# A transformer layer on eight cores: the last tile handled apart, and a weight subtraction moved from VectorE to GpSimd

## The chip, the cores and the metric

The kernel runs on the 8 cores of one Trainium2 chip, each with 2 of the 16 sequences, without any exchange between cores. A core has TensorE (PE, matrix products), VectorE (DVE), ScalarE (ACT), GpSimd (POOL) and SyncE (SP, which here only issues transfers). Each engine works through its own queue in order and waits at semaphores. The metric is the device time of the slowest core, in microseconds (us).

## The reference, cut to what matters

```python
# x: (16, 2048, 1024); 16 query heads, 4 key/value heads of 64, causal
h = layernorm(x)
q, k, v = h @ Wq + bq, h @ Wk + bk, h @ Wv + bv
q, k = rotary(q), rotary(k)                    # concat(x1*cos - x2*sin, x1*sin - x2*cos)
ctx = softmax(causal(q @ k.T / 8)) @ v
x = x + layernorm(ctx @ Wo + bo)
# ffn: one complex matrix product, W_real and W_imag unfolded from small factors
h = layernorm(x)
x = x + layernorm(h @ Wffn + bias)             # Wffn: (1024, 1024), built from G1 and G2
```

## The kernel before, in words

A core has 32 tiles of 128 rows (16 for each sequence). A tile g goes through these steps, by the names of the plan: `st1`, `ag1`, `ep1` (VectorE, statistics of x), `r1`, `n1`, `xb` (GpSimd: reciprocal root, shift, normalised tile in bf16), `xtd` (SP: transposing transfer; the first tiles are turned by TensorE, `xp`, and copied out of PSUM by VectorE, `xc`), `qkv` (TensorE, three blocks of 512 columns), `rot` (VectorE, two products with the cosine and sine tables, L976 and L978), `rotp` (GpSimd, two subtractions, L1244, which make the rotated keys and queries), transfers that turn them (`ktd`, `qtd`), `s` (TensorE, score products, L822), the exponentials (ScalarE, L1170), `mask` (GpSimd, L1252, the diagonal block), `av` (TensorE, context products, L843), `rec` and `norm` (VectorE, division by the sum, L1019 and L1028), `ctd` (SP, turns the context), `wo` (TensorE, output projection), `we`, `st2`, `ag2`, `ep2`, `r2`, `x1` (first residual, L1067), `st3`, `ag3`, `ep3`, `r3`, `n3`, `x1b` (GpSimd, normalised tile in bf16, L1334), `x1d` (SP, turns it), `ffn` (TensorE), `fe` (VectorE, copies it out of PSUM, L1094), `st4` (L887), `ag4`, `ep4`, `r4`, `m4` (GpSimd, L1314 and L1320), `x2` (VectorE, second residual, L1119), `y` (GpSimd, adds the shift, L1327) and `yo` (SP, stores the tile).

A normalised row has a mean of zero, so the kernel subtracts the last row of a weight matrix from all others and uses the place of the last input for the bias. For the qkv weights VectorE does this (`sub`, L903) in three blocks of columns, each of three operations; TensorE waits for each block in tile 0. For the ffn weights VectorE does it too (`fsub`, L915) in four operations of 3072, 2048, 2048 and 1024 columns; the ffn product of tile 0 and its turning transfer wait for them.

Dense products (`qkv`, `wo`, `ffn`, all L736) are issued in two ways. A `d` step drives the two halves of the array's rows with 64 inputs each, each half for a block of its own if there is one (a pair), or one half alone (single). An `f` step drives all 128 rows. Score products use the halves, context products and turns all rows; between the two ways of use lies a change of mode.

The order of every engine's queue is made ahead, by `plan()`: a simulation with a duration and a priority for each step, which takes what is ready by its own clock. Its knobs (`look`, `early`, `full`) say when TensorE waits, pairs or uses all rows. The program then issues exactly this order.

## Time and profile before

| | us |
|---|---|
| median of 3 runs | 906.72 (906.62 to 950.24) |
| the profiled execution | 907.1 |
| its span, first to last instruction, slowest core (core 4) | 905.6 |
| spans of the 8 cores | 896.8 to 905.6 |
| TensorE busy | 789.8 (87%) |
| ScalarE busy | 622.0 (69%) |
| VectorE busy | 586.5 (65%) |
| GpSimd busy | 529.3 (58%) |

Times in the rows are microseconds from the start of the span. TensorE's busy time counts overlapping products once; the granted clock (PEclk) is a share of full speed, with 1.00 for 2.4 GHz and 0.50 for 1.2 GHz. In the chain of waits each row is a start, a duration and the instruction that ran or was waited for; "issue" is time in which nothing that the profile shows was waited for.

### The profile page before, as it was taken

The page shows a single profiled execution, that of the slowest core. Times are in us where ns is not written, and L with a number is a line of the kernel's source. Part 1 is how long each engine was busy: PE and PEld are TensorE (multiplying, and loading weights), DVE is VectorE, ACT ScalarE, POOL GpSimd, SP SyncE. Part 2 cuts the span into 40 slices and gives each one's busy share as a digit, 9 for nine tenths or more (in the row PEclk, how much of TensorE's full clock was granted, in tenths as well). Part 3 has the DMA queues.
Part 4 walks back from the last instruction along what each step waited for, and adds up shares of the span by engine and source line. Part 5 has one row for each costly group of instructions (what it writes and reads, how often), then busy time and mean ns, then how long its engine had stood idle before and what let it go on. Part 6 is the DMA issues. An engine that isn't in the chain of part 4 may idle for free.

```text
span 905.6 us, 26928 instructions; the slowest of 8 cores (896.8 to 905.6 us)
## 1 busy us (share of the span) xinstructions
PE 789.8 (87%) x9050; PEld 419.6 (46%) x9050; DVE 586.5 (65%) x1351; ACT 622.0 (69%) x681; POOL 529.3 (58%) x753
## 2 busy tenths in 40 slices
PE   2499889999999999988999698999999999898842
PEld 2144435434554555554554344544555455454421
DVE  6778777787674765645578778786865675452241
ACT  2026549248997899899875245877988999898900
POOL 5487675688573656355376748868755564432222
PEclk9799899999999999999999899999999999797875
DMA  9954444345332533123235525435424343121011
GB/s 162 199 94 58 95 99 104 90 100 121 74 85 63 108 87 95 50 52 89 51 74 125 102 81 112 99 97 112 108 53 95 74 98 63 37 37 48 13 36 35
DMA packets 153141, 76.37 MB, mean 84 GB/s; under 512 B 140016, under 2 KB 143248, under 8 KB 153008
## 3 DMA queue, kind: packets, MB, share of 16 engines
q1 hardware_dynamic: 148272, 68.44, 33.5%
...
## 4 chain that ended last, share of the span: by engine, by line
PE 54%; issue 12%; POOL 10%; DVE 8%; DMA 8%; ACT 6%; DVEq 0%; POOLq 0%; SPq 0%; ACTq 0%
PE dn_ps L736 31%; PE dn_ps L843 11%; PE s_ps L822 10%; POOL rot L1244 4%; ACT e_s L1170 4%; DMA ctxt<-ctxs 2%; DMA wqkv_s<-wqkv 2%; DMA x1t<-x1b 2%; DVE st L887 1%; DVE pb L978 1%; ACT sqs L1152 1%; PE s_ps L736 1%; DVE x1f L1067 1%; PE dn_ps L805 1%; POOL rs L1314 1%
## 5 line engine op out<-in xcount | busy, mean ns | idle before, releaser
L1170 ACT ACTIVATE e_s<-s_ps,cbias 128x1024 bf16<-128x1024 f32 x544 | 567.2, 1114 | 115.8 <-PE s_ps L822 110.2
L736 PE MATMUL dn_ps<-wqkv_s,xt_s 64*128 64x512 bf16 (+1 forms) x1324 | 263.9, 385 | 16.2 <-DVE wqkv_s L903 12.8
L822 PE MATMUL s_ps<-qt_s,kt_s 64*128 64x512 bf16 x1088 | 218.9, 394 | 11.6 <-ACT e_s L1170 10.5
L736 PE MATMUL dn_ps<-wffn_s,x1t 64*128 64x512 bf16 (+1 forms) x974 | 193.4, 398 | 17.9 <-DMA x1t<-x1b 16.8
L843 PEld LDWEIGHTS dn_ps<-v_s,e_s 128*128 128x128 bf16 x4244 | 152.7, 98 | 107.4 <-issue 104.5
L736 PE MATMUL dn_ps<-wo_s,ctxt 64*128 64x512 bf16 (+1 forms) x933 | 191.3, 400 | 9.1 <-DMA ctxt<-ctxs 8.7
L843 PE MATMUL dn_ps<-v_s,e_s 128*128 128x65 bf16 x4244 | 185.2, 196 | 15.5 <-ACT e_s L1170 10.2
L736 PEld LDWEIGHTS dn_ps<-wqkv_s,xt_s 64*128 64x128 bf16 (+1 forms) x1324 | 94.6, 96 | 88.4 <-issue 37.7
L1252 POOL TENSOR_SCALAR_AFFINE_SELECT e_s<-e_s 128x512 bf16<-128x512 bf16 x128 | 80.4, 652 | 58.4 <-ACT e_s L1170 58.2
L1244 POOL TENSOR_TENSOR rot<-pa,pb 128x256 bf16<-128x256 f32 (+1 forms) x96 | 73.2, 762 | 63.8 <-DVE pb L978 63.1
L1152 ACT ACTIVATE sqs<-rot 128x1024 bf16<-128x1024 bf16 x32 | 33.7, 1054 | 108.3 <-POOL rot L1244 108.2
L822 PEld LDWEIGHTS s_ps<-qt_s,kt_s 64*128 64x128 bf16 x1088 | 61.7, 94 | 94.0 <-issue 75.4
L736 PEld LDWEIGHTS dn_ps<-wffn_s,x1t 64*128 64x128 bf16 (+1 forms) x974 | 72.0, 98 | 68.4 <-issue 35.3
L736 PEld LDWEIGHTS dn_ps<-wo_s,ctxt 64*128 64x128 bf16 (+1 forms) x933 | 71.8, 99 | 59.7 <-issue 28.3
L1094 DVE COPY fo<-dn_ps 128x512 f32<-128x512 f32 x63 | 42.3, 685 | 76.2 <-PE dn_ps L736 75.9
L887 DVE BATCH_NORM_STATS2 st<-x1f 128x6 f32<-128x512 f32 x128 | 85.1, 683 | 2.8
L1041 DVE TENSOR_TENSOR x1f<-dn_ps,bob 128x512 f32<-128x512 f32 x61 | 41.2, 687 | 58.5 <-PE dn_ps L736 58.1
L1244 POOL TENSOR_TENSOR rot<-pb,pa 128x256 bf16<-128x256 f32 (+1 forms) x96 | 74.4, 775 | 0.0
L976 DVE TENSOR_TENSOR pa<-dn_ps,cos_s 128x512 f32<-128x512 f32 (+1 forms) x91 | 53.8, 592 | 19.4 <-PE dn_ps L736 18.4
L1289 POOL TENSOR_TENSOR rs<-ve,power 128x1 f32<-128x1 f32 x32 | 17.6, 550 | 71.2 <-DVE ve L890 71.2
L1067 DVE SCALAR_TENSOR_TENSOR x1f<-x1f,rs,xf 128x1024 f32<-128x1024 f32 x32 | 42.3, 1323 | 22.2 <-POOL rs L1275 22.0
L1119 DVE SCALAR_TENSOR_TENSOR x1f<-fo,rs,x1f 128x1024 f32<-128x1024 f32 x32 | 43.4, 1356 | 16.3 <-POOL rs L1289 16.1
...
## 6 DMA issues: line engine op xcount, KB each, us to landing
...
ctxt<-ctxs SPq DMA_TRANSPOSE x32, 3.2
x1t<-x1b SPq DMA_TRANSPOSE x32, 3.1
kt_s<-rot SPq DMA_TRANSPOSE x30, 2.5
```

What stands on the lines that cost most here:

```text
L736: mm = t.matmul(f32_of(job), src, w[rows, m * width + nb * 512:m * width + (nb + 1) * 512], start=start, stop=stop, tile_position=(at, 0))
L822: mm = t.matmul(ps[:, o + 512 * b:o + 512 * b + 512], ktv[rows, H, kv_slot(g, blk)], qt[g % QT_BUFS][rows, 4 * H * 128:(4 * H + 4) * 128], ...
L843: mm = t.matmul(ps[:, o + h * 65:o + (h + 1) * 65], esb[:, es + h * 128:es + (h + 1) * 128], vsb[:, at:at + 65], start=(idx == 0 and h == ...
L887: v.bn_stats(out=dst[:, 6 * nb:6 * nb + 6], in_=src[:, 512 * nb:512 * nb + 512]).then_inc(out_sem, 1)
L976: v.tensor_tensor(out=bass.AP(pa[q % 3], 0, [[512, 128], [64, w], [2, 32], [1, 2]]), in0=src, in1=bass.AP(cost, i * 32, [[512, 128], [0, w ...
L1067: v.scalar_tensor_tensor(out=x1f[g % X1_BUFS][:], in0=x1f[g % X1_BUFS][:], scalar=rs2[g % 2][:, 0:1], in1=xf[g % X_BUFS][:], op0=ALU.mult, ...
L1094: v.tensor_copy(out=fo[:, 512 * nb:512 * nb + 512], in_=f32_of(("ffn", g, nb))).then_inc(v_fe, 1)
L1119: v.scalar_tensor_tensor(out=x1f[g % X1_BUFS][:], in0=fo[:], scalar=rs4[g % 2][:, 0:1], in1=x1f[g % X1_BUFS][:], op0=ALU.mult, op1=ALU.add ...
L1152: a.activation(out=sqs[:], in_=rot[g % 2][:, 0:1024], func=AF.Square, accum_out=qkp[g % 2][:, 0:1]).then_inc(a_sq, 1)
L1170: a.activation(out=bass.AP(esb, ea, [[E_WIDTH, 128], [eb - ea, 2], [1, 512]]), in_=bass.AP(ps, o, [[2048, 128], [512, 2], [1, 512]]), func ...
L1244: op = p.tensor_tensor(out=out, in0=in0, in1=in1, op=ALU.subtract)
L1252: p.affine_select(out=esb[:, es:es + 512], in_=esb[:, es:es + 512], pattern=[[0, 4], [1, 128]], compare_op=ALU.is_ge, fill=zero, base=0, c ...
```

## The change

Last tile (`LAST`, tile 31): the context and x1 are turned by TensorE (`cp`, `x1p`, 8 transposes each) and copied out of PSUM by VectorE (`cc`, `x1c`) instead of by transfers. Products whose result nobody reads (`warm`) are issued behind the last context product (4), behind the first turn (3), behind the output projection (34) and behind the second turn (3). Once no context product is left, dense work is issued in `f` steps. The copy `fe` is left out, `st4` and `x2` read PSUM, `x2` runs in two halves, and `y` goes to ScalarE in two halves, each with a transfer of its own. `fsub` goes from VectorE's to GpSimd's queue. The knobs of the plan change, and in a group of context products a wait may name the latest exponential that the plan holds done by then. All of it cut to its core:

```diff
+LAST = NTILES - 1
+MERGE = 500
+WARM = (4, 3, 34, 3)
...
-    kn = dict(look=500, early=1, full=1, q=0.0, w=1.6, f=2.8)
+    kn = dict(look=300, early=2, full=0, q=0.0, w=1.6, f=2.8)
...
-        "fe": ("DVE", 1, 600, 690, halves, lambda g, nb: (("ffn", g, nb), old("x2", g - 1))),
+        "fe": ("DVE", 1, 600, 690, halves[:2 * LAST], lambda g, nb: (("ffn", g, nb), old("x2", g - 1))),
...
-        "fsub": ("DVE", 6, 1160, 1250, [(k,) for k in range(4)], lambda k: (("st1", 2, 1),)),
+        "fsub": ("POOL", 5, 2300, 2400, [(k,) for k in range(4)], lambda k: (("st1", 2, 1),)),
...
-        "ctd": ("SP", 0, 1200, DMA_TR, tiles, lambda g: (("norm", g, 3), old("wo", g - 2, 1))),
-        "x1d": ("SP", 0, 1200, DMA_TR, tiles, lambda g: (("x1b", g), ("fsub", 3), old("ffn", g - 2, 1))),
+        "ctd": ("SP", 0, 1200, DMA_TR, most, lambda g: (("norm", g, 3), old("wo", g - 2, 1))),
+        "x1d": ("SP", 0, 1200, DMA_TR, most, lambda g: (("x1b", g), ("fsub", 3), old("ffn", g - 2, 1))),
...
+                elif tail and (fresh or lane[0] is not None):
                     act = "switch"
...
+                elif tail:
+                    act = "f" if fresh or lane[0] is not None else None
...
+                if tr[0] in ("cp", "x1p") and WARM[0]:
+                    order["PE"].append(("warm", WARM[1 if tr[0] == "cp" else 3]))
...
-                order["PE"].append(("av", a_next))
+                if group == 0 or u >= known:
+                    known = max(u, max((AVS[a_next + k][4] for k in range(n_av)
+                                        if done["e", AVS[a_next + k][4]] <= t - MERGE), default=u)) + 1
+                order["PE"].append(("av", a_next, known))
...
+                if a_next == n_avs and WARM[0]:
+                    order["PE"].append(("warm", WARM[0]))
...
+                if ended and w["job"] == ("wo", LAST, 1) and w["job"] in done and WARM[0]:
+                    order["PE"].append(("warm", WARM[2]))
...
+    order["ACT"] += [("y", LAST, nb) for nb in range(2)]
+    order["SP"] += [("yo", LAST, nb) for nb in range(2)]
...
+                elif name == "cp":
+                    g = ev[1]
+                    if unmet(v_norm, 4 * (g + 1)):
+                        t.wait_ge(v_norm, 4 * (g + 1))
+                    wait_bank(ev)
+                    for c in range(8):
+                        mm = t.transpose(bf16_of(ev, c * 128, (c + 1) * 128), ctxs[g % 2][:, c * 128:(c + 1) * 128], eyeb[:])
...
+                elif name == "warm":
+                    if unmet(a_e, len(UNITS)):
+                        t.wait_ge(a_e, len(UNITS))
+                    for _ in range(ev[1]):
+                        t.matmul(s_ps[:, 0:512], eyeb[:], wo[:, 0:512], start=True, stop=True)
...
-                    if unmet(a_e, u + 1):
-                        t.wait_ge(a_e, u + 1)
                     if idx == 0:
                         if unmet(g_mask, 4 * g + j + 1):
                             t.wait_ge(g_mask, 4 * g + j + 1)
+                    if unmet(a_e, ev[2]):
+                        t.wait_ge(a_e, ev[2])
+                    if idx == 0:
                         if unmet(v_v, g + 1):
...
-                    v.tensor_tensor(out=part, in0=part, in1=bass.AP(x1t, 0, [[2 * D, rows], [0, n], [1, 1024]]),
-                                    op=ALU.subtract).then_inc(v_fsub, 1)
...
+                    v.tensor_copy(out=ctxt[:, side_of(g)], in_=bf16_of(("cp", g))).then_inc(v_cc, 1)
...
+                    if g == LAST:
+                        if unmet(p_ffn[nb], g + 1):
+                            v.wait_ge(p_ffn[nb], g + 1)
+                        v.bn_stats(out=st4[:, 6 * nb:6 * nb + 6], in_=f32_of(("ffn", g, nb))).then_inc(v_st4, 1)
+                    else:
+                        if unmet(v_fe, 2 * g + nb + 1):
+                            v.wait_ge(v_fe, 2 * g + nb + 1)
+                        stats(st4, fo, nb, v_st4)
...
+                    if g == LAST:
+                        for nb in range(2):
+                            cs = slice(512 * nb, 512 * nb + 512)
+                            v.scalar_tensor_tensor(out=x1f[g % X1_BUFS][:, cs], in0=f32_of(("ffn", g, nb)),
+                                                   scalar=rs4[g % 2][:, 0:1], in1=x1f[g % X1_BUFS][:, cs],
+                                                   op0=ALU.mult, op1=ALU.add).then_inc(v_x2, 1)
+                    else:
+                        v.scalar_tensor_tensor(out=x1f[g % X1_BUFS][:], in0=fo[:], scalar=rs4[g % 2][:, 0:1],
+                                               in1=x1f[g % X1_BUFS][:], op0=ALU.mult, op1=ALU.add).then_inc(v_x2, 1)
...
+                elif name == "y":
+                    g, nb = ev[1:]
+                    cs = slice(512 * nb, 512 * nb + 512)
+                    if unmet(v_x2, g + nb + 1):
+                        a.wait_ge(v_x2, g + nb + 1)
+                    if unmet(g_n4, g + 1):
+                        a.wait_ge(g_n4, g + 1)
+                    a.activation(out=x1f[g % X1_BUFS][:, cs], in_=x1f[g % X1_BUFS][:, cs], func=AF.Identity,
+                                 scale=1.0, bias=rs4[g % 2][:, 2:3]).then_inc(a_y, 1)
...
+                elif name == "fsub":
+                    if unmet(v_fl, 2):
+                        p.wait_ge(v_fl, 2)
+                    if unmet(e_wg[0], 8):
+                        p.wait_ge(e_wg[0], 8)
+                    if unmet(e_wg[1], 8):
+                        p.wait_ge(e_wg[1], 8)
+                    c, n, rows = ((0, 3, 128), (3, 2, 128), (5, 2, 128), (7, 1, 127))[g]
+                    part = bass.AP(wffn, c * 1024, [[8192, rows], [1024, n], [1, 1024]])
+                    p.tensor_tensor(out=part, in0=part, in1=bass.AP(x1t, 0, [[2 * D, rows], [0, n], [1, 1024]]),
+                                    op=ALU.subtract).then_inc(g_fsub, 1)
...
+                elif g == LAST:
+                    cs = slice(512 * ev[2], 512 * ev[2] + 512)
+                    if unmet(a_y, ev[2] + 1):
+                        s.wait_ge(a_y, ev[2] + 1)
+                    s.dma_start(out=y_d[sq, i * 128:(i + 1) * 128, cs],
+                                in_=x1f[g % X1_BUFS][:, cs]).then_inc(s_y[g % X1_BUFS], 16)
```

The queue of GpSimd at the start (`rot0` holds tile 0's rotated keys and queries, `rs10` and `rs11` the reciprocal roots of tiles 2 and 3, `xb0` and `xb1` their normalised rows). Before:

```order
L1244 TENSOR_TENSOR rot0<-pa0,pb0 128x4x32 [waits dve_rot]
L1244 TENSOR_TENSOR rot0<-pb0,pa0 128x4x32
L1244 TENSOR_TENSOR rot0<-pa1,pb1 128x8x32 [waits dve_rot]
L1244 TENSOR_TENSOR rot0<-pb1,pa1 128x8x32
L1295 TENSOR_TENSOR rs10<-ve,power 128x1 [waits dve_var1,pool_xb]
L1259 TENSOR_SCALAR rs10<-rs10,mv10 128x1 [waits pool_rstd1]
L1217 TENSOR_SCALAR xb0<-xf2,rs10 128x1023 [waits pool_nmr1,pe_x_turned]
L1295 TENSOR_TENSOR rs11<-ve,power 128x1 [waits dve_var1,pool_xb]
L1259 TENSOR_SCALAR rs11<-rs11,mv11 128x1 [waits pool_rstd1]
L1217 TENSOR_SCALAR xb1<-xf3,rs11 128x1023 [waits pool_nmr1,pe_x_turned]
L1244 TENSOR_TENSOR rot0<-pa2,pb2 128x8x32 [waits dve_rot]
L1244 TENSOR_TENSOR rot0<-pb2,pa2 128x8x32
```

After:

```order
L1326 TENSOR_TENSOR rot0<-pa0,pb0 128x4x32 [waits dve_rot]
L1326 TENSOR_TENSOR rot0<-pb0,pa0 128x4x32
L1345 TENSOR_TENSOR wffn_s<-wffn_s,x1t 128x3072 [waits act_wffn,dve_wffn]
L1388 TENSOR_TENSOR rs10<-ve,power 128x1 [waits dve_var1,pool_xb]
L1345 TENSOR_TENSOR wffn_s<-wffn_s,x1t 128x2048
L1326 TENSOR_TENSOR rot0<-pa1,pb1 128x8x32 [waits dve_rot]
L1326 TENSOR_TENSOR rot0<-pb1,pa1 128x8x32
L1388 TENSOR_TENSOR rs11<-ve,power 128x1 [waits dve_var1,pool_xb]
L1352 TENSOR_SCALAR rs10<-rs10,mv10 128x1 [waits pool_rstd1]
L1352 TENSOR_SCALAR rs11<-rs11,mv11 128x1 [waits pool_rstd1]
L1299 TENSOR_SCALAR xb0<-xf2,rs10 128x1023 [waits pool_nmr1,pe_x_turned]
L1299 TENSOR_SCALAR xb1<-xf3,rs11 128x1023 [waits pool_nmr1,pe_x_turned]
```

Two of the four subtractions (L1345) now stand ahead of the second rotary block of tile 0 (L1326, 128x8x32), and the reciprocal root of tile 2 stands between them.

TensorE's queue at the end (L843 and L899 are the last context products, L736 and L770 dense products, L851 the products that nobody reads, L837 the turn of the context). Before:

```order
L843 MATMUL dn_ps<-v_s,e_s 128x65 [waits pool_mask,dve_norm]
L843 MATMUL dn_ps<-v_s,e_s 128x65 x63
L736 MATMUL dn_ps<-wffn_s,x1t 128x512 x4
L736 MATMUL dn_ps<-wo_s,ctxt 128x512 [waits ctxt_in1,dve_norm]
L736 MATMUL dn_ps<-wo_s,ctxt 128x512 [waits dve_norm]
L736 MATMUL dn_ps<-wo_s,ctxt 128x512 x14
L736 MATMUL dn_ps<-wo_s,ctxt 128x512 [waits pe_lower_rows_left]
L736 MATMUL dn_ps<-wo_s,ctxt 128x512
L736 MATMUL dn_ps<-wo_s,ctxt 128x512 [waits pe_upper_rows_left]
L736 MATMUL dn_ps<-wo_s,ctxt 128x512 x13
L736 MATMUL dn_ps<-wffn_s,x1t 128x512 [waits x1t_in1,dve_ffn_out]
```

After:

```order
L899 MATMUL dn_ps<-v_s,e_s 128x65 [waits pool_mask,dve_norm]
L899 MATMUL dn_ps<-v_s,e_s 128x65 x63
L851 MATMUL s_ps<-wo_s,eyeb 128x512 x4
L837 MATMUL dn_ps<-eyeb,ctxs1 128x128 [waits dve_norm,dve_ffn_out]
L837 MATMUL dn_ps<-eyeb,ctxs1 128x128 x7
L851 MATMUL s_ps<-wo_s,eyeb 128x512 x3
L770 MATMUL dn_ps<-wo_s,ctxt 128x512 [waits dve_ctxt,dve_ffn_out]
L770 MATMUL dn_ps<-wo_s,ctxt 128x512 x15
L851 MATMUL s_ps<-wo_s,eyeb 128x512 x34
L845 MATMUL dn_ps<-eyeb,x1b1 128x128 [waits pool_x1b]
L845 MATMUL dn_ps<-eyeb,x1b1 128x128 x7
L851 MATMUL s_ps<-wo_s,eyeb 128x512 x3
```

The ffn product of tile 30 no longer stands behind the context products, the transfer `ctxt_in1` is no longer waited for, and the output projection has 16 steps in a row with all rows of the array, half of the columns after the other, instead of 32 in pairs.

VectorE's queue at the end, the ffn part of the last tile. Before:

```order
L1094 COPY fo<-dn_ps 128x512 [waits pe_ffn0,dve_x2]
L1094 COPY fo<-dn_ps 128x512 [waits pe_ffn1]
L887 BN_STATS st4<-fo 128x6 [waits dve_ffn_out] x2
L1107 BN_AGGR mv41<-st4 128x2 [waits dve_st4,pool_shift4]
L890 TENSOR_SCALAR ve<-mv41 128x1 [waits dve_mv4]
L1119 SCALAR_TENSOR_TENSOR x1f1<-fo,rs41,x1f1 128x1024 [waits pool_rstd4,pool_x1b]
```

After:

```order
L985 COPY x1t<-dn_ps 128x1024 [waits pe_x1_turned]
L1163 BN_STATS st4<-dn_ps 128x6 [waits pe_ffn0]
L1163 BN_STATS st4<-dn_ps 128x6 [waits pe_ffn1]
L1173 BN_AGGR mv41<-st4 128x2 [waits dve_st4,pool_shift4]
L946 TENSOR_SCALAR ve<-mv41 128x1 [waits dve_mv4]
L1188 SCALAR_TENSOR_TENSOR x1f1<-dn_ps,rs41,x1f1 128x512 [waits pool_rstd4,pool_x1b]
L1188 SCALAR_TENSOR_TENSOR x1f1<-dn_ps,rs41,x1f1 128x512
```

The copies of L1094 are gone, a copy for the turn (L985) is new, and statistics and residual take the product from PSUM.

## Rows read from the trace of the kernel before

**Rows 1.** Chain of waits in the middle, TensorE: start, duration, instruction, count

```profile
803.13 1.08 PE dn_ps L736 x10
804.21 0.21 PE s_ps L822 x2
...
805.18 0.32 PE s_ps L822 x2
```

**Rows 2.** Stretches: length, busy PE, PEld, DVE, ACT, POOL (counts), PEclk, DMA share, GB/s

```profile
30.00:45.00 15.00, 5.13 (x17) 1.63 (x19) 14.17 (x21) 0.00 (x0) 5.35 (x7) 0.65 1.06 196
45.00:60.00 15.00, 14.71 (x118) 7.74 (x115) 11.62 (x26) 1.66 (x4) 11.79 (x14) 0.90 0.64 110
60.00:75.00 15.00, 14.55 (x134) 6.83 (x133) 12.07 (x34) 8.80 (x14) 14.48 (x23) 1.00 0.48 57
```

**Rows 3.** Chain of waits at the start, from the second block's subtraction on

```profile
34.78 3.36 PE dn_ps L736 x8
...
42.09 1.06 DVE wqkv_s L903
...
43.59 4.76 PE dn_ps L736 x14
```

**Rows 4.** Timeline of GpSimd: start, us, line, operation, idle before it

```profile
55.49 0.84 POOL L1244 TENSOR_TENSOR rot<-pa,pb 128x256 bf16<-128x256 f32 x1
...
67.84 0.51 POOL L1244 TENSOR_TENSOR rot<-pa,pb 128x128 bf16<-128x128 f32 x1 [0.19 <-issue]
```

**Rows 5.** Groups by shape: count, busy us, mean ns, idle before them

```profile
L1252 POOL TENSOR_SCALAR_AFFINE_SELECT e_s<-e_s 128x512 bf16<-128x512 bf16 x128 | 80.4, 652 | 58.4 <-ACT e_s L1170 58.2
...
L915 DVE TENSOR_TENSOR wffn_s<-wffn_s,x1t 128x3072 bf16<-128x3072 bf16 x1 | 1.8, 1759 | 0.0
```

**Rows 6.** VectorE and GpSimd side by side, timeline from 38 us

```profile
39.44 3.70 DVE L903 TENSOR_TENSOR wqkv_s<-wqkv_s,ctxt 128x2048 bf16<-128x2048 bf16 x3
...
39.67 1.68 POOL L1244 TENSOR_TENSOR rot<-pa,pb 128x256 bf16<-128x256 f32 x1 [7.32 <-DVE pb L978]
```

**Rows 7.** Chain of waits of the last tile

```profile
863.51 0.43 DVE ctxs L1028
864.11 3.90 DMA ctxt<-ctxs
...
868.25 3.70 PE dn_ps L736 x16
871.97 2.90 PE dn_ps L736 x15
...
876.84 0.69 DVE st L887
...
883.27 0.28 POOL rs L1266
...
885.16 3.04 DMA x1t<-x1b
...
888.53 3.69 PE dn_ps L736 x16
892.25 3.00 PE dn_ps L736 x15
...
897.22 0.69 DVE st L887
...
899.46 1.37 POOL rs L1314
```

**Rows 8.** Timeline: a turn by TensorE and a copy out of PSUM

```profile
50.41 0.69 DVE L924 COPY xt_s<-dn_ps 128x1024 bf16<-128x1024 bf16 x1 [1.67 <-PE dn_ps L736]
...
61.42 0.62 PE L795 MATMUL dn_ps<-eyeb,rot 128*128 128x128 bf16 x8
```

**Rows 9.** A stretch of the last tile, columns as in rows 2

```profile
868.00:872.00 4.00, 3.72 (x17) 1.94 (x18) 1.12 (x1) 0.00 (x0) 2.56 (x3) 0.50 0.04 15
```

**Rows 10.** TensorE's waits, by who was waited for: us in total, times, longest

```profile
PE dn_ps L843 <- ACT e_s L1170: 10.2, 24, 1.2
```

More of the change, by code:

```diff
@@ L213, in plan @@
                 "bmax": lambda g: [("nt", g)] if g < PE_NORM else [],
[L214 removed]
+                "xc": lambda g: [("xp", g)], "kc": lambda g: [("kp", g)], "qc": lambda g: [("qp", g)],
+                "cc": lambda g: [("cp", g)], "x1c": lambda g: [("x1p", g)]}
     kv_left = {}
     s_pair = 1
[L217 removed]
+    mode, group, known = 64, 0, 0
     lane = {0: None, 64: None}
@@ L258, in transpose_of @@
     def transpose_of(t, free):
-        for what, src, n in (("nt", ("sq",), PE_NORM), ("kp", ("rotp", 0), PE_QK), ("qp", ("rotp", 2), PE_QK),
+        for what, src, n in (("cp", ("norm", 3), NTILES), ("x1p", ("x1b",), NTILES), ("nt", ("sq",), PE_NORM), ("kp", ("rotp", 0), PE_QK), ("qp", ("rotp", 2), PE_QK),
                              ("xp", ("xb",), PE_X)):
@@ L796, in _ @@
                     mm.then_inc(p_qp, 1)
+                elif name == "cp":
[5 more added lines that the diff above has]
+                        mm = t.transpose(bf16_of(ev, c * 128, (c + 1) * 128), ctxs[g % 2][:, c * 128:(c + 1) * 128], eyeb[:])
+                    mm.then_inc(p_cp, 1)
+                elif name == "x1p":
+                    g = ev[1]
+                    if unmet(g_x1b, g + 1):
+                        t.wait_ge(g_x1b, g + 1)
+                    wait_bank(ev)
+                    for c in range(8):
+                        mm = t.transpose(bf16_of(ev, c * 128, (c + 1) * 128), x1b[g % 2][:, c * 128:(c + 1) * 128], eyeb[:])
+                    mm.then_inc(p_x1p, 1)
+                elif name == "warm":
[3 more added lines that the diff above has]
+                        t.matmul(s_ps[:, 0:512], eyeb[:], wo[:, 0:512], start=True, stop=True)
                 elif name == "nt":
@@ L924, in _ @@
                     v.tensor_copy(out=xt[g % 2][:], in_=bf16_of(("xp", g))).then_inc(v_xc, 1)
+                elif name == "cc":
+                    if unmet(p_cp, 1):
+                        v.wait_ge(p_cp, 1)
+                    if unmet(p_wo[0], g - 1):
+                        v.wait_ge(p_wo[0], g - 1)
+                    if unmet(p_wo[1], g - 1):
+                        v.wait_ge(p_wo[1], g - 1)
+                    v.tensor_copy(out=ctxt[:, side_of(g)], in_=bf16_of(("cp", g))).then_inc(v_cc, 1)
+                elif name == "x1c":
+                    if unmet(p_x1p, 1):
+                        v.wait_ge(p_x1p, 1)
+                    if unmet(p_ffn[0], g - 1):
+                        v.wait_ge(p_ffn[0], g - 1)
+                    if unmet(p_ffn[1], g - 1):
+                        v.wait_ge(p_ffn[1], g - 1)
+                    v.tensor_copy(out=x1t[:, side_of(g)], in_=bf16_of(("x1p", g))).then_inc(v_x1c, 1)
                 elif name == "kc":
@@ L1354, in _ @@
             s.dma_start(out=eyef[:], in_=eye_d).then_inc(s_eye, 16)
-            for what, g in order["SP"]:
+            for ev in order["SP"]:
+                what, g = ev[:2]
                 sq, i = divmod(g, NT)
```

62 lines of the change are left out of this document (31 added, 31 removed).

## Prediction, made before the changed kernel was run

> **What bounds the kernel now.** I read the table by stretches first, then the chain of waits at both ends, then the groups by shape. In the chain of the middle [rows 1] the reader is to see TensorE with hardly a break: ten half-array matmuls in 1.08 us, so 0.216 us for each pair that fills the array, a score pair at 0.21 us, and 0.32 us for the score pair behind a context group, so about 0.105 us for each change between half-array and full-array work. Two ends are different. At the start TensorE is busy 5.13 of 15 us in the stretch from 30 us and then nearly full, and GpSimd is idle for 9.65 and 3.2 us of the stretches from 30 and 45 us, and busy for 14.48 of the 15 from 60 us on [rows 2]. The chain there goes through the subtraction on VectorE (L903), which releases TensorE at 34.78 and 43.59 us [rows 3]. At the end there is nothing left but the last tile: from the end of its normalisation (863.51 + 0.43 = 863.94) to 905.6 us one operation waits for the one before [rows 7], 41.7 us in which TensorE is granted half its clock (0.50 in the stretch of 868 to 872 us, that is the 1.2 GHz level; it had waited for the turning transfer since 863.94) [rows 9].
>
> **The change part by part: the last tile.** All from [rows 7] and [rows 8], with some 0.14 us for each hand-over between engines.
> (a) The transfer that turns the context lies between 863.94 and 868.25: 4.3 us. In its place come 8 transposes (0.62 us for the 8 of L795), a copy of 128x1024 out of PSUM (0.69 us) and three hand-overs: 1.7 us. Saves 2.6.
> (b) The output projection takes 3.70 + 2.90 = 6.6 us, 16 steps at half clock. At full clock 16 x 0.216 = 3.45: saves 3.15. With the 4 and 3 idle matmuls (0.86 and 0.65 us, each beside work of VectorE) TensorE has no gap over 0.7 us since its busy stretch, so I take full clock. At half clock it saves nothing.
> (c) Full-array steps finish the first half of the columns 8 steps before the second, so the eviction (0.69) and statistics (0.69) of the first half are covered by TensorE; only those of the second half remain, 1.5 us where 876.84 + 0.69 - 874.87 = 2.7 stand now. Saves 1.1.
> (d) The second turn: 885.16 to 888.53 plus the issue, 3.5 us, becomes 1.7. Saves 1.8.
> (e) The ffn product: 6.7 us to 3.45 if TensorE is warm. The 34 idle matmuls are 34 x 0.216 = 7.3 us and run beside the 9 us in which VectorE and GpSimd make x1 and its norm, so about 2 us of idle are left in front of the second turn, less than the idle after which the clock was found at half now. Saves 3.2. At half clock the 34 take 14.5 us, overrun that cover by 5 us and the product stays at 6.7.
> (f) The eviction copies go and the statistics read PSUM, the first half covered: from 895.25 to 897.22 + 0.69 = 897.9 now, 2.7 us, to 0.8. Saves 1.8.
> (g) The multiply-add by halves, y on ScalarE by halves and two transfers. The shift on GpSimd (L1314) takes 1.37 us beside VectorE's multiply-add where the same form takes 0.28 (L1266); with an input in PSUM that may go. Bounds: 0 and 1.4. I take 0.5, since a table load of ScalarE may come in.
> Sum of (a) to (g): 2.6 + 3.15 + 1.1 + 1.8 + 3.2 + 1.8 + 0.5 = 14.2 us less; 15.1 at best, and some 3 (14.2 - 6.35 - 5) with the clock at half in both products.
>
> **The subtraction on GpSimd.** On VectorE it is four operations of 3072, 2048, 2048 and 1024 columns, the first 1.76 us [rows 5]. The order shows where they go: the first two ahead of the turn of tile 0's second third, the others among the next. No row has this operation on GpSimd. Upper bound, the same operation with two inputs in SBUF: L1244 takes 0.84 us for 256 columns and 0.51 for 128 [rows 4], so 2.58 ns a column and 0.18 us each: 8.1 + 5.5 + 5.5 + 2.8 = 21.9 us. Lower bound, one input in bf16: L1252 with 652 ns for 512 columns, 1.27 ns a column [rows 5]: 10.4 us. The operation is nearest to L1244, so I take the upper one.
> The Trainium skill (GPSIMD Engine Reference, 3.1) has 4497 ns for a two-input add of 2048 fp32 columns, about 2.2 ns a column, and calls such work the wrong use of this engine; by that estimate the four would take 18 us.
>
> What it holds up. [rows 6] show a second thing: L903's three operations take 3.70 us together while L1244 runs beside them, and that L1244 takes 1.68 us instead of 0.84 [rows 4]. They take turns, each waiting for the other's operation. The Trainium skill (SBUF — State Buffer, Who interferes with whom) calls this an exclusive lock for the whole instruction between a VectorE operation with two SBUF inputs and GpSimd; by that rule, the trace agrees. So the walk is:
> - The subtraction for the second third (now done when TensorE starts at 34.78) gets the first GpSimd operation between its pieces: 8.1 us later, some 42.7.
> - GpSimd needs tile 2's variance, which VectorE makes behind that, so its second operation runs from 45 to 50.5. TensorE's 8 matmuls (3.4 us) and the rotary products (1.3 us) are through by 47.5; the subtraction for the last third waits for 50.5 and then takes turns with L1244 for 3.7 us: 54.2, where 43.15 (42.09 + 1.06) stands now. 11 us late.
> - Behind it GpSimd has 8.3 us more of its own in a stretch in which it is already full, and only its idle before 60 us was there to take any. The rotated keys and queries come some 10 to 12 us late, and from 45 us on TensorE has no slack to give that back [rows 2].
> Against that VectorE loses its 5 us, which takes a little off. I take 9.5 us more. With the lower rate the first step is 3.9 us, the second operation ends before VectorE asks, and the sum is about 3; the upper end is 14.
>
> **The planner's other choices.** Counted in the order: steps of the array (pairs, full ones, and single halves) go from 1844 to 1872 and changes of array mode from 583 to 528: 28 x 0.216 = 6.0 us more and 55 x 0.105 = 5.8 us less [rows 1]. Of the waits for exponentials in front of context products 106 are left of 127, and 9 of them name a later exponential than the product needs, together by 30 products of 0.13 us: 4 us if all are late. But 24 of the 127 are unmet now, 10.2 us [rows 10], so I take zero for all of this, with 6 us to either side.
>
> **Sum.** 905.6 - 14.2 + 9.5 + 0 = 900.9 us of span. The execution that was profiled took 907.1, so 1.5 lie around the span, and it was 0.4 above the median of 906.72: 902 us.
>
> **Rivals.**
> 1. GpSimd is fast. It works at the one-input rate, the start loses 3 us: 906.7 - 14.2 + 3 = 896. For it: [rows 4] show no two-input operation on plain bf16 rows, L1244 reads fp32 with a stride. Against: same operation, two inputs.
> 2. TensorE stays at half clock in the last tile, and the 34 idle matmuls overrun: 906.7 - 3 + 9.5 = 913. For it: [rows 9] have half clock in this place. Against: the gaps in front of each product shrink to under 3 us.
> 3. Slower: nothing of the GpSimd work is hidden. The plan counts 2.3 us for each subtraction, 9.2 in all, and the queues behind it are laid for that; with 21.9 us every engine meets GpSimd late in turn, and the whole 21.9 us go into TensorE's time: 906.7 - 14.2 + 21.9 = 914. It decides from 14.2 us on. For it: GpSimd is full from 60 us on [rows 2]. Against: of its time between 30 and 60 us a good 12 us are idle, and the first two operations lie there.
> 4. The order gains: the 28 additional steps fall into time in which TensorE would wait, so only the 5.8 us for fewer mode changes count: 896; together with rival 1, 889.
>
> **Numbers.** Forecast 0.45, rival 1 0.20, rival 2 0.08, rival 3 0.12, rival 4 0.15. The time is that of the likeliest, 902. The range runs from 890, just above both favourable rivals together, to 915, past rivals 2 and 3. A measurement of this kernel can tell about 2%, 18 us: faster means under 888.6, which needs rivals 1 and 4 and the best of (g), or a start that hides the GpSimd work altogether: 0.13. Slower means over 924.9, rivals 2 and 3 in one: 0.04. The same: 0.83.
>
> **What would show it.** In the profile after: (1) the four subtractions on GpSimd, 8.1, 5.5, 5.5 and 2.8 us, and an L903 operation stretched by some 8 us between them; TensorE's third start of L736 at about 54 instead of 43.59. (2) The last tile from the end of its normalisation to the end of the span in 27 to 28 us instead of 41.7, at a granted clock of 1.00. (3) TensorE's time between 100 and 850 us alike within 6 us. I am wrong if the GpSimd operations take less than 3 us for 2048 columns, if the last tile's products take 0.43 us a step, or if TensorE's time in the middle moves by over 10 us.

## The result, and the profile after

The changed kernel takes 912.09 us (median) where the kernel before takes 906.82 on the same chip: a ratio of 1.0058, with a 95% interval of 1.004 to 1.0076. It is 5.3 us slower; the forecast was 902, 4.7 faster. 912.09 lies inside the range of 890 to 915, but the sign is the other one. (Medians here and below hold a few executions in which one die ran at a lower clock; the ratios leave them out, so where the two disagree both differences are given.)

| us | before | after |
|---|---|---|
| the profiled execution | 907.1 | 910.2 |
| its span, slowest core | 905.6 (core 4) | 908.7 (core 3) |
| last normalisation, mean of the 8 cores | 859.4 | 874.9 |
| from there to the end of the span, mean (every core within 0.15) | 41.6 | 27.0 |
| TensorE, GpSimd busy | 789.8, 529.3 | 799.4, 540.6 |

So the last tile gave 14.6 us, and everything ahead of it lost 15.5 (as means over the cores; the slowest core's span, which is the metric, grew by 3.1 in this pair of executions). The timelines of GpSimd, VectorE and TensorE at the start (start, duration, engine, line, operation) answer to [rows 3, 5, 6]:

```profile
31.17 6.95 POOL L1345 TENSOR_TENSOR wffn_s<-wffn_s,x1t 128x3072 bf16<-128x3072 bf16 x1
...
41.52 4.04 POOL L1345 TENSOR_TENSOR wffn_s<-wffn_s,x1t 128x2048 bf16<-128x2048 bf16 x1
45.53 1.82 POOL L1326 TENSOR_TENSOR rot<-pa,pb 128x256 bf16<-128x256 f32 x1
...
53.72 4.05 POOL L1345 TENSOR_TENSOR wffn_s<-wffn_s,x1t 128x2048 bf16<-128x2048 bf16 x1
...
62.12 2.12 POOL L1345 TENSOR_TENSOR wffn_s<-wffn_s,x1t 127x1024 bf16<-127x1024 bf16 x1
```

```profile
21.32 2.43 DVE L959 TENSOR_TENSOR wqkv_s<-wqkv_s,ctxt 128x2048 bf16<-128x2048 bf16 x3
30.92 8.35 DVE L959 TENSOR_TENSOR wqkv_s<-wqkv_s,ctxt 128x2048 bf16<-128x2048 bf16 x3
43.92 5.21 DVE L959 TENSOR_TENSOR wqkv_s<-wqkv_s,ctxt 128x2048 bf16<-128x2048 bf16 x3
...
49.58 5.22 PE L770 MATMUL dn_ps<-wqkv_s,xt_s 128*128 128x512 bf16 x32 [6.97 <-DVE wqkv_s L959]
```

The four subtractions take 6.95 + 4.04 + 4.05 + 2.12 = 17.2 us on GpSimd. The second of VectorE's own subtractions (L959) stands beside the first of them and takes 8.35 us for its three operations; the third takes 5.21 where [rows 6] had 3.70. TensorE's third start is at 49.58, where [rows 3] had 43.59. These are single cores; as means over the eight the third start is at 50.2 and was at 43.6. The stretches, columns as in [rows 2]:

```profile
30.00:45.00 15.00, 3.46 (x10) 1.15 (x10) 13.96 (x15) 0.00 (x0) 11.91 (x5) 0.66 1.03 203
45.00:60.00 15.00, 10.42 (x84) 5.53 (x85) 10.18 (x17) 0.53 (x1) 14.06 (x14) 0.77 0.52 82
60.00:75.00 15.00, 14.85 (x127) 6.78 (x124) 11.15 (x30) 6.17 (x12) 13.84 (x20) 1.00 0.11 23
```

GpSimd, which had been busy for 5.35 and 11.79 us of the first two stretches [rows 2], is busy for 11.91 and 14.06, and TensorE has lost 1.7 and 4.3 us of work by 60 us. The chain of waits of the last tile, against [rows 7]:

```profile
878.71 0.20 DVE recipd L1080
879.00 0.43 DVE ctxs L1089
...
879.57 0.93 DVE x1f L1192
...
880.97 0.19 DVE recipd L1080
881.25 0.44 DVE ctxs L1089
...
881.94 0.62 PE dn_ps L837 x8
882.65 0.70 DVE ctxt L977
...
883.60 3.63 PE dn_ps L770 x16
...
896.41 0.62 PE dn_ps L845 x8
897.12 0.70 DVE x1t L985
...
897.96 3.63 PE dn_ps L770 x16
901.68 0.71 DVE st L1163
```

From the end of the normalisation to the first product it is 1.9 us, from x1b to the second 1.7, and both products take 3.63 us: the granted clock is 1.00 from 881 to 901 us, the upper level. One row is new: the multiply-add of tile 30 (x1f L1192) stands in VectorE's queue ahead of the last normalisation, so it delays that instead of lying in the tail.

For the middle there is one measure that does not depend on the core shown: the end of each tile's last normalisation, as a mean over the eight cores, less that of before. It is worked out from all the traces, for the experiments too:

```
us later than before, tile   0     4     8    12    16    24    28    31
after                      5.0  10.0   3.3  12.1  12.5  16.1  15.0  15.5
sub_back                   0.5   6.8  -0.6   7.4   5.8  10.4   9.3   9.8
tail_only                  0.1   0.8   0.9   0.5  -0.0   0.3   0.3  -0.2
back_unmerged (chip +3.3)  2.1   8.7   1.9  10.0   9.1  13.3  12.1  12.2
tail_merged   (chip +3.3)  1.2   2.5   3.6   4.7   4.8   5.2   5.2   4.5
no_sub        (chip +3.3)  3.6   4.4  11.2  13.8  16.0  21.1  22.9  25.7
old_knobs                  7.1  12.0  15.4  16.8  15.5  10.2  22.0  25.9
sub_late      (chip +3.3)  5.2  15.3   9.7  19.0  20.8  24.2  23.2  23.1
```

"Chip +3.3": a second chip, on which the kernel before takes 910.15 us, not 906.85. It has no trace of the kernel before, so the rows stand against that of the first chip, and where in the span its 3.3 us arise is not known; these rows are best compared with one another. Single tiles wobble, since an order finishes its tiles in other turns; the last column is the sum. Each kernel below is the changed one with the edit shown.

### The profile page after: what moved, and what is told of

The parts are those of the page before. It is cut to its first block, busy times and chain, and to the rows that moved or that the text cites. A ratio compares the mean times of both kernels' runs of the same rounds, so it can differ in the third digit from the quotient of the medians.

```text
span 908.7 us, 27319 instructions; the slowest of 8 cores (896.4 to 908.7 us)
## 1 busy us (share of the span) xinstructions
PE 799.4 (88%) x9243; PEld 437.5 (48%) x9243; DVE 598.4 (66%) x1348; ACT 622.5 (69%) x683; POOL 540.6 (59%) x756
## 4 chain that ended last, share of the span: by engine, by line
PE 49%; issue 12%; DVE 11%; POOL 10%; ACT 9%; DMA 8%; DVEq 0%; SPq 0%; ACTq 0%; POOLq 0%
PE dn_ps L770 29%; PE s_ps L877 9%; PE dn_ps L899 9%; ACT e_s L1252 7%; POOL rot L1326 4%; DMA x1t<-x1b 3%; DVE st L943 2%; DMA wqkv_s<-wqkv 2%; DMA xf<-x 2%; ACT sqs L1225 2%; DVE pb L1039 2%; DVE wqkv_s L959 1%; POOL e_s L1334 1%; DMA ctxt<-ctxs 1%; POOL x1b L1427 1%
## 5 line engine op out<-in xcount | busy, mean ns | idle before, releaser
L770 PE MATMUL dn_ps<-wqkv_s,xt_s 64*128 64x512 bf16 (+1 forms) x1425 | 280.6, 390 | 24.6 <-DVE wqkv_s L959 19.6
L877 PE MATMUL s_ps<-qt_s,kt_s 64*128 64x512 bf16 x1088 | 218.4, 391 | 17.2 <-ACT e_s L1252 16.0
L770 PE MATMUL dn_ps<-wffn_s,x1t 64*128 64x512 bf16 (+1 forms) x989 | 203.8, 400 | 11.0 <-DMA x1t<-x1b 8.2
L899 PEld LDWEIGHTS dn_ps<-v_s,e_s 128*128 128x128 bf16 x4288 | 152.1, 98 | 106.4 <-issue 104.7
L899 PE MATMUL dn_ps<-v_s,e_s 128*128 128x65 bf16 x4288 | 184.6, 195 | 17.5 <-ACT e_s L1252 10.0
L770 PE MATMUL dn_ps<-wo_s,ctxt 64*128 64x512 bf16 (+1 forms) x995 | 197.2, 382 | 3.1 <-DMA ctxt<-ctxs 1.7
L770 PEld LDWEIGHTS dn_ps<-wqkv_s,xt_s 64*128 64x128 bf16 (+1 forms) x1425 | 103.1, 96 | 93.6 <-issue 39.2
L1334 POOL TENSOR_SCALAR_AFFINE_SELECT e_s<-e_s 128x512 bf16<-128x512 bf16 x128 | 85.2, 689 | 59.4 <-ACT e_s L1252 59.1
L770 PEld LDWEIGHTS dn_ps<-wffn_s,x1t 64*128 64x128 bf16 (+1 forms) x989 | 75.0, 99 | 62.3 <-issue 26.2
L1326 POOL TENSOR_TENSOR rot<-pa,pb 128x256 bf16<-128x256 f32 (+1 forms) x96 | 76.3, 794 | 42.3 <-DVE pb L1039 41.8
L770 PEld LDWEIGHTS dn_ps<-wo_s,ctxt 64*128 64x128 bf16 (+1 forms) x995 | 76.3, 95 | 45.5 <-issue 9.7
L1102 DVE TENSOR_TENSOR x1f<-dn_ps,bob 128x512 f32<-128x512 f32 x64 | 43.6, 686 | 54.8 <-PE dn_ps L770 54.7
L1326 POOL TENSOR_TENSOR rot<-pb,pa 128x256 bf16<-128x256 f32 (+1 forms) x96 | 73.8, 769 | 0.0
L1128 DVE SCALAR_TENSOR_TENSOR x1f<-x1f,rs,xf 128x1024 f32<-128x1024 f32 x32 | 43.8, 1368 | 14.9 <-POOL rs L1368 14.6
L1039 DVE TENSOR_TENSOR pb<-dn_ps,sin_s 128x512 f32<-128x512 f32 (+1 forms) x91 | 53.4, 587 | 0.0
```

The costliest lines, as they stand in the source:

```text
L770: mm = t.matmul(f32_of(job), src, w[rows, m * width + nb * 512:m * width + (nb + 1) * 512], start=start, stop=stop, tile_position=(at, 0))
L877: mm = t.matmul(ps[:, o + 512 * b:o + 512 * b + 512], ktv[rows, H, kv_slot(g, blk)], qt[g % QT_BUFS][rows, 4 * H * 128:(4 * H + 4) * 128], ...
L899: mm = t.matmul(ps[:, o + h * 65:o + (h + 1) * 65], esb[:, es + h * 128:es + (h + 1) * 128], vsb[:, at:at + 65], start=(idx == 0 and h == ...
L1039: v.tensor_tensor(out=bass.AP(pb[q % 3], 0, [[512, 128], [64, w], [2, 32], [1, 2]]), in0=src, in1=bass.AP(sint, i * 32, [[512, 128], [0, w ...
L1102: v.tensor_tensor(out=x1f[g % X1_BUFS][:, cs], in0=f32_of(("wo", g, nb)), in1=bob[:, cs], op=ALU.add).then_inc(v_we, 1)
L1128: v.scalar_tensor_tensor(out=x1f[g % X1_BUFS][:], in0=x1f[g % X1_BUFS][:], scalar=rs2[g % 2][:, 0:1], in1=xf[g % X_BUFS][:], op0=ALU.mult, ...
```

## Experiments: which part costs

**sub_back.** The order stays row for row; only the ffn subtraction is taken out of GpSimd's list and put back on VectorE.

```diff
+    order["POOL"] = [ev for ev in order["POOL"] if ev[0] != "fsub"]
+    for k, behind in enumerate((("ep1", 2), ("ag1", 3), ("ep1", 3), ("vc", 1))):
+        order["DVE"].insert(order["DVE"].index(behind) + 1, ("fsub", k))
```

> The changed kernel with every queue in its order, only the four ffn subtractions taken out of GpSimd's queue and put into VectorE's at the places that they had before. Theory A (the move costs at the start what the trace shows there, 6 to 7 us, it stays to the end, and the rest of the loss comes from the plan's other order): 912.1 - 6.5 = 905.5 us. Rival B (the move is behind most of the loss, since the late GpSimd throws the later queues out of step): 912.1 - 15 = 897 us. Rival C (the start's delay is soaked up later): 911 to 912 us.

906.11 us, ratio 0.9991 (0.9975 to 1.0008). The move of the subtraction costs (1.0058 - 0.9991) x 907 = 6 us, not 9.5. TensorE's third start is at 46.0 here (mean of the cores), so of its 6.7 us of delay in the changed kernel 4.2 come with the move and 2.4 with the order. And 906 with the last tile improved by over 10 us means that as much again is lost elsewhere.

**tail_only.** The subtraction on VectorE, the old planner numbers, no merged waits. Only the last tile is changed.

```diff
-MERGE = 500
+MERGE = 1e9
-    kn = dict(look=300, early=2, full=0, q=0.0, w=1.6, f=2.8)
+    kn = dict(look=500, early=1, full=1, q=0.0, w=1.6, f=2.8)
-        "fsub": ("POOL", 5, 2300, 2400, [(k,) for k in range(4)], lambda k: (("st1", 2, 1),)),
+        "fsub": ("DVE", 6, 1160, 1250, [(k,) for k in range(4)], lambda k: (("st1", 2, 1),)),
```

> The changed kernel with the old knobs of the plan, the old waits ahead of the context products and the subtractions on VectorE, so only the last tile is handled apart; the queues are those of before up to that tile. Theory A: 906.8 - 14.5 = 892.3 us, if the second residual of tile 30 does not stand in front of the last normalisation; with it 893.5. Rival D (the last tile gives less, as its dense work ahead of the end is placed otherwise): 897 us or more.

895.74 us, ratio 0.9851 (0.9784 to 0.9918); the same kernel was run again as tail_again, below: 895.82 and 0.9888 (0.9869 to 0.9907). Up to the last tile it runs as before (-0.2 us in the table). The whole result is now split into three steps between measured kernels, which add up by construction: 906.85 - 11.1 (last tile) + 10.4 (from tail_only to sub_back) + 6.0 (subtraction on GpSimd) = 912.1. (With tail_again's ratio, 10.2 and 9.3 stand in place of 11.1 and 10.4; with tail_only's own, whose interval is wide, 13.5 and 12.7.) The 10.4 us are the part that I had put at nought: the planner's new numbers and the merged waits. In the traces they are 10.0 us ahead of the last normalisation (9.8 against -0.2), and sub_back's last tile gives 2.6 of them back (27.1 us from there to the end, against 29.7 in tail_only), 1.4 of which are tile 30's multiply-add, which only changes sides. That leaves 7.4 as a mean over the cores, and 9.3 to 10.4 on the slowest.

**old_knobs.** As changed, planned with the old numbers.

```diff
-    kn = dict(look=300, early=2, full=0, q=0.0, w=1.6, f=2.8)
+    kn = dict(look=500, early=1, full=1, q=0.0, w=1.6, f=2.8)
```

> The changed kernel planned with the old knobs (look 500, early 1, full 1); the merged waits, the last tile and the subtractions on GpSimd stay. Theory A (the new knobs cost the 8 to 11 us that start and last tile leave unexplained): 902 to 904 us. Rival B (they cost nothing): 912 us.

917.86 us, ratio 1.0129 (1.0107 to 1.0151): both expectations missed on the low side. The old numbers are not good as such; with the subtraction on GpSimd in the plan they give an order that is worse than the new one by 6 us.

**no_sub.** As changed, the subtraction planned on VectorE, so with the new numbers and an order of its own.

```diff
-        "fsub": ("POOL", 5, 2300, 2400, [(k,) for k in range(4)], lambda k: (("st1", 2, 1),)),
+        "fsub": ("DVE", 6, 1160, 1250, [(k,) for k in range(4)], lambda k: (("st1", 2, 1),)),
```

> The changed kernel with the ffn subtraction on VectorE, its order planned anew with the changed planner numbers (look 300, early 2, full 0) and the merged waits. Two measured kernels differ by 10.4 us (906.1 with the changed order and the subtraction back on VectorE, 895.7 with the old planner numbers and unmerged waits). Theory K (the changed planner numbers make a slower order, whoever subtracts): 903 to 909. Theory P (that order was only bad because it was planned for a subtraction on GpSimd): 895 to 899.

Ratio 1.0164 (1.0135 to 1.0193), 923 us on the second chip: 13 (medians) to 15 (ratio) above the kernel before on it, worse than either theory had. Theory P falls. Theory K has the right sign, but "new numbers, slower order" is too simple beside old_knobs: which numbers are better depends on where the subtraction is. no_sub's order is planned with the numbers of sub_back's and for the engine that subtracts there, and yet it is 16 us slower by the ratios.

**back_unmerged and tail_merged.** sub_back without merged waits, tail_only with them; the order is the same in each pair.

```diff
-MERGE = 500
+MERGE = 1e9
```

> The changed kernel's order, row for row, the subtraction back on VectorE, and each attention product waiting for its own exp unit again instead of for the group's last one. Theory K (the order costs the 10.4 us): 904 to 908, as with merged waits (906.1). Theory M (the merged waits cost them, since a group starts only when its last exp unit is there): 895 to 899.

> The old planner numbers and the subtraction on VectorE with only the last tile changed (895.7 unmerged), and now the merged waits in it. Same order of work on each engine. Theory K: 894 to 898. Theory M: 903 to 907.

Ratios 0.9971 (0.9951 to 0.999) against sub_back's 0.9991, and 0.9899 (0.9878 to 0.992) against 0.9888 of tail_again and 0.9851 of tail_only. By the middles merging costs 1.8 us in the one pair and 1.0 or 4.4 in the other, and the intervals of each pair overlap. (The members of a pair ran on different chips, each against the kernel before on its own.) Theory M, which had all of it there, falls. Without merging, the two orders stand 0.9971 against 0.9888 or 0.9851: 7.5 to 11 us; with merging, 0.9991 against 0.9899, 8.3. So most of the loss is the order's.

**Where in the order.** Between the last normalisations of tile 0 and tile 31, TensorE's matmuls in the traces (union of their times, mean of 8 cores), beside what is counted in the order:

```
               steps  mode changes   window  busy   idle in gaps <0.45 us   longer
before          1844       583        786.6  730.0         24.4              32.2
tail_only       1840       584        786.3  729.3         24.2              32.8
sub_back        1872       528        795.9  732.8         25.9              37.2
after           1872       528        797.1  733.5         25.5              38.1
no_sub          1867       522        808.7  738.0         25.0              45.7
old_knobs       1821       574        805.4  739.5         30.3              35.7
```

Against tail_only, sub_back has 3.5 us more work, 1.7 more in short gaps and 4.4 more in waits. The 56 mode changes less did not shorten the gaps. TensorE's waits between 60 and 840 us on core 2 (us in total, times, longest), tail_only and then sub_back:

```profile
PE dn_ps L860 <- ACT sqs L1240: 17.5, 12, 6.5
PE s_ps L877 <- ACT e_s L1263: 9.9, 25, 0.9
...
PE dn_ps L770 <- DMA x1t<-x1b: 2.9, 5, 0.9
...
PE dn_ps L899 <- POOL e_s L1345: 1.1, 2, 0.9
```

```profile
PE s_ps L880 <- ACT e_s L1266: 13.5, 28, 1.4
PE dn_ps L773 <- DMA x1t<-x1b: 8.6, 8, 2.5
...
PE dn_ps L863 <- ACT sqs L1243: 4.7, 5, 1.8
PE dn_ps L902 <- POOL e_s L1348: 3.6, 6, 1.5
```

As means over the eight cores, between the same two ends as the table, the waits for the squares of rotated rows (sqs) fall from 17.1 to 5.0 us, while those for exponentials grow from 20.8 to 25.3, for the turned x1 from 2.8 to 7.4, for VectorE's rotary products (pb) from 3.9 to 8.2 and for masks from 0.9 to 3.6. Neither column of counts ranks the kernels. Nor does the plan see the loss: the simulation in `plan()` ends at 850.1 us for tail_only's order and at 849.2 for the changed one, which it holds for the better. Which numbers of the three (look, early, full) does it was not tried, and why the new order has these waits stays open.

## Experiments: how the subtraction costs

**sub_moved.** The kernel before with nothing but the subtraction moved, its order otherwise kept.

```diff
+    order["DVE"] = [ev for ev in order["DVE"] if ev[0] != "fsub"]
+    for k, behind in enumerate((("rotp", 0, 0), ("r1", 2), ("r1", 4), ("n1", 4))):
+        order["POOL"].insert(order["POOL"].index(behind) + 1, ("fsub", k))
```

> The kernel before with every queue in its order, only the four ffn subtractions moved to GpSimd's queue at the places of the changed kernel. Theory A: 906.8 + 6.5 = 913.3 us, with the norm of tile 0 some 6 us late and that of tile 31 as late. Rival B: 906.8 + 15 = 922 us. Rival C: 907 to 908 us.

Ratio 1.0143 (1.0007 to 1.0279), 13 us with a wide interval; in its trace the last normalisation of tile 0 is 15.1 us late and that of tile 31 15.6 (means of the cores). All of it arises at the start, and none is given back in the 787 us between. The last tile, which the edit does not touch, takes 39.0 us instead of 41.6: its turning transfer is shorter (3.05 us for 3.90), so TensorE idles 3.8 us instead of 4.6, and the wo product takes 5.6 us instead of 6.7. The timeline, VectorE's operation first, then GpSimd's:

```profile
31.64 8.35 DVE L906 TENSOR_TENSOR wqkv_s<-wqkv_s,ctxt 128x2048 bf16<-128x2048 bf16 x3
```

```profile
31.88 6.96 POOL L1255 TENSOR_TENSOR wffn_s<-wffn_s,x1t 128x3072 bf16<-128x3072 bf16 x1
45.23 1.68 POOL L1236 TENSOR_TENSOR rot<-pa,pb 128x256 bf16<-128x256 f32 x1 [6.39 <-DVE pb L970]
...
49.52 4.04 POOL L1255 TENSOR_TENSOR wffn_s<-wffn_s,x1t 128x2048 bf16<-128x2048 bf16 x1
...
54.04 1.20 POOL L1209 TENSOR_SCALAR xb<-xf,rs 128x1023 bf16<-128x1023 f32 x1 [0.24 <-POOL rs L1262]
```

The rotation that had stood at 39.67 [rows 6] is at 45.23: 5.6 us, the stretch of VectorE's 2.57 to 8.35. With the second operation in the queue the next x tile follows at 54.04, and the other two operations come behind. In this order 15.1 of the 17.2 us reach the last normalisation of tile 0. The changed kernel's order, which was planned with the subtraction there, lets 4.5 through (5.0 less sub_back's 0.5), and 6 to the end: it is worth some 7 to 10 us at the start.

**sub_late.** The changed kernel's order, with the four operations set behind the stretch in which VectorE subtracts.

```diff
+    order["POOL"] = [ev for ev in order["POOL"] if ev[0] != "fsub"]
+    for k, behind in enumerate((("xb", 3), ("rotp", 1, 2), ("rotp", 2, 2), ("rotp", 3, 2))):
+        order["POOL"].insert(order["POOL"].index(behind) + 1, ("fsub", k))
```

> The changed kernel with its order kept, the four GpSimd subtractions (7.0, 4.0, 4.0, 2.1 us) set later in GpSimd's queue only: behind the second pair of x tiles and behind the rotations of tiles 1, 2 and 3, when VectorE has done its own subtractions from the qkv weights. Theory L (the 6 us that the move costs are VectorE's own subtraction stretched from 2.6 to 8.4 us beside the first GpSimd operation, and what waits for it at TensorE): VectorE's rows return to 2.6 and 3.7 us, TensorE's third third starts near 43, the time is 905.5 to 908.5. Rival Q (17.2 us more in GpSimd's queue delay the rotations and masks wherever they stand): 911 to 915.

Ratio 1.0075 (1.0052 to 1.0099). Against sub_back (0.9991), whose waits are merged as here, that is 7.6 us for the subtraction; against back_unmerged (0.9971), on the same chip, 9.4. It is not less than the 6 at its old place, and whether it is more the intervals do not settle (the changed kernel has 1.004 to 1.0076). VectorE's rows did return, and TensorE's waits of 28 to 110 us show what came instead; sub_back's longest wait for a mask there is 0.2 us:

```profile
32.56 2.57 DVE L962 TENSOR_TENSOR wqkv_s<-wqkv_s,ctxt 128x2048 bf16<-128x2048 bf16 x3
43.22 3.70 DVE L962 TENSOR_TENSOR wqkv_s<-wqkv_s,ctxt 128x2048 bf16<-128x2048 bf16 x3
```

```profile
51.00 5.99 POOL L1348 TENSOR_TENSOR wffn_s<-wffn_s,x1t 128x3072 bf16<-128x3072 bf16 x1
```

```profile
PE dn_ps L902 <- POOL e_s L1337: 4.3, 1, 4.3
...
PE dn_ps L863 <- DVE qt_s L997: 1.7, 1, 1.7
```

Of theory L VectorE's rows came true. TensorE's third start did not come near 43: as a mean it is at 46.9, where this order has it with the subtraction on VectorE too (46.0 in sub_back, 47.3 in back_unmerged). The time did not come true either; rival Q had it. Taking turns with VectorE is one way to pay; what waits behind the subtraction in GpSimd's own queue, a mask above all, is the other.

## Experiments: the last tile and its idle matmuls

**tail_again, tail_warm, tail_cold.** tail_only with 34 and with 43 idle matmuls (products whose result nobody reads) behind the output projection wo, and with none at all, so also without the 4, 3 and 3.

```diff
-WARM = (4, 3, 34, 3)
+WARM = (4, 3, 43, 3)
```

```diff
-WARM = (4, 3, 34, 3)
+WARM = (0, 0, 0, 0)
```

> The kernel of tail_only once more, in more rounds, as the base of the next two: 895 to 897 where the kernel before has 906.9, that is a ratio of 0.987.

> tail_only with 43 idle matmuls behind the last wo product instead of 34. In tail_only's trace the 34 end at about 881 us and the x1 turn starts at 883.4; the ffn product after it starts at the lower clock on every core and takes 4.84 us, where it takes 3.61 in the changed kernel. Theory W (idle matmuls up to the turn keep the clock): the ffn product takes 3.6 us and the time is 1.0 to 1.4 us under that of tail_again. Rival (the clock falls all the same, or the turn comes later behind the nine added matmuls of 0.22 us): 4.84 stays, and the time is the same or up to 1 us longer.

> tail_only without any idle matmul. Theory W (the clock falls while TensorE waits for normalizations, and the idle matmuls are worth the difference): wo and ffn products of the last tile at 6.6 us each instead of 3.6 and 4.8, two turns at 1.2 instead of 0.62: 5 to 7 us over tail_again. Rival (the clock stays up in such waits, so they are worth nothing): within 1 us of tail_again.

| | ratio (95%) | median us | norm to end, mean us | wo, ffn product us |
|---|---|---|---|---|
| tail_again | 0.9888 (0.9869 to 0.9907) | 895.82 | 29.7 | 3.61, 4.8 to 4.9 |
| tail_warm | 0.9852 (0.9829 to 0.9874) | 893.04 | 28.4 | 3.61, 3.61 |
| tail_cold | 0.988 (0.9855 to 0.9906) | 896.09 | 29.6 | 3.61, 5.0 to 5.1 |

tail_warm is the best kernel of the case: theory W holds for it, 1.2 to 1.3 us in the last tile of every core. But tail_cold refutes W's price for no idle matmuls at all, 5 to 7 us: it is level with tail_again. From its chain, and its stretches with columns as in [rows 2]:

```profile
881.44 1.02 PE dn_ps L845 x8
882.56 0.70 DVE x1t L996
883.26 0.14 issue
883.39 5.06 PE dn_ps L770 x16
```

```profile
883.00:885.00 2.00, 1.61 (x4) 0.59 (x5) 0.25 (x1) 0.00 (x0) 0.00 (x0) 0.50 0.00 0
885.00:887.00 2.00, 2.00 (x8) 0.77 (x7) 0.18 (x1) 0.00 (x0) 0.00 (x0) 0.67 0.00 0
887.00:888.50 1.50, 1.44 (x7) 0.47 (x5) 0.51 (x1) 0.00 (x0) 0.00 (x0) 1.00 0.00 0
```

The wo product is at full clock without help, since the turn in front of it is short (TensorE idles 1.3 us between the turn and the product, where the transfer had left it 4.6). The turn and the ffn product begin at the lower clock after 9.84 us of idle, but the product ends at the upper one: 5.06 us, not 6.7. tail_only's 34 idle matmuls end near 881 and leave 2.5 us of idle ahead of the turn (tail_only, core 4, then its stretches):

```profile
873.42 7.50 PE L851 MATMUL s_ps<-wo_s,eyeb 128*128 128x512 bf16 x33
...
883.44 0.61 PE L845 MATMUL dn_ps<-eyeb,x1b 128*128 128x128 bf16 x8 [2.51 <-POOL x1b L1427]
...
884.99 4.88 PE L770 MATMUL dn_ps<-wffn_s,x1t 128*128 128x512 bf16 x16
```

```profile
880.90:883.40 2.50, 0.03 (x1) 0.00 (x0) 0.00 (x0) 0.00 (x0) 1.87 (x3) 1.00 0.00 0
885.00:887.00 2.00, 2.00 (x6) 0.68 (x6) 0.00 (x0) 0.00 (x0) 0.00 (x0) 0.50 0.00 0
```

So with them the turn takes 0.4 us less and the product 0.2 less, and as much is lost ahead: from the last normalisation to the wo product it is 2.75 us with the first four and three, 2.05 without (they hold back the last steps of tile 30's ffn product and, behind these, VectorE's copy of it and of the turned context).

In the changed kernel the same 34 leave less idle, and there they did hold the clock (core 3):

```profile
887.05 7.50 PE L851 MATMUL s_ps<-wo_s,eyeb 128*128 128x512 bf16 x34
896.41 0.61 PE L845 MATMUL dn_ps<-eyeb,x1b 128*128 128x128 bf16 x8 [1.86 <-POOL x1b L1427]
```

Behind 1.86 us of idle its ffn product takes 3.61 us on all eight cores, behind 2.5 us tail_only's takes 4.8 to 4.9 on all eight. The difference of 0.65 us comes with tile 30's multiply-add, which tail_only has in the last tile. So 34 are worth nothing in tail_only, but beside tail_cold's 1.01 and 5.06 us they go with a gain of 1.8 us in the changed kernel; that kernel was not run without them.

## Why the prediction was wrong, point by point

- **The step that failed** is the planner's other choices: "I take zero for all of this, with 6 us to either side". The runs show 10.4 us more (tail_only against sub_back, same chip; 9.3 with tail_again), outside my bounds. The terms were 28 steps against 55 mode changes, +6.0 and -5.8. Busy time and short gaps, in which both must show, grew by 3.5 + 1.7 = 5.2 us and not by 0.2: the saving by fewer mode changes is not there. And for TensorE's waits I had a term only where they were merged; they grew by 4.4. Between the last normalisations of tiles 0 and 31 it is 9.6 us, and in the changed kernel against the one before 10.5, past my own mark ("if TensorE's time in the middle moves by over 10 us"). Its busy time between 100 and 850 us, which sign (3) can also be read as, is alike within 2 us (695.2 and 697.2) and shows none of this. Rival 4, the order gains, had the wrong sign. Why the order is slower, and by which of its three numbers, stays open.
- **The subtraction at the start**: the mechanism as forecast, the sizes off. 17.2 us on GpSimd for my 21.9 (2.1 ns a column for my 2.58). The Trainium skill's figure (GPSIMD Engine Reference, 3.1) had led to an estimate of 18 us; the trace agrees with it, within 5%. VectorE's three operations were stretched by 5.8 us, not 8, and the third start came 6.0 us late (49.58; as a mean 6.7, of which 2.4 are the order's), not 10.4 (54). The term was 9.5, of which 6.0 stand. Rival 1, the one-input rate (1.27 ns a column), did not happen.
- Rival 3, nothing hidden, is nearly what sub_moved shows (15.1 of 17.2 us): it is the case of an order that was not made for the move, not of this one.
- **The last tile** was 14.2 in the sum, and 14.6 stand in the profile. 1.4 of these are tile 30's multiply-add, which only went ahead of the last normalisation (from there it is 29.7 us, and 28.4 with the clock up throughout, in kernels that keep it behind). With it left behind and the clock up, the gain is 41.6 - 28.4 = 13.2 us.
- **(b) and (e)** had the right numbers (3.61 us each for 3.45), but I gave the idle matmuls the credit for both. (b), 3.0 us, comes with the short turn alone. Of (e)'s 3.1, 1.6 come without any, since the clock rises during the product. The rest did hang on the 34, and by little: with 1.86 us of idle behind them, my "about 2", it is all there, and with 2.5 only 0.2 of it.
- Rival 2, half clock and an overrun: not in the changed kernel, and without any idle matmul (tail_cold) the wo product is at full clock and the ffn product only begins at half. I had also read half clock too widely: in the kernel before the granted clock is 0.90 from 864 to 868 us, 0.50 to 872, 0.66 to 875 and 0.59 to 888, so not half in the whole last tile.
- **The sum**: 902 needed -14.2 + 9.5 + 0. Measured, it is -11.1 + 6.0 + 10.4 = +5.3. The first term is smaller here than in the profile since in tail_only the ffn product starts at the lower clock and tile 30's multiply-add lies in the last tile. Two terms of the three were overestimates that nearly cancel; the third decided the sign. That 912 lies inside the range is luck: its upper part was there for rivals 2 and 3, and neither happened.
